# Folded weights of the first stage: batch element 1's sum on ScalarE and GpSimd, loads split over two queues

**Trace summary.** One profiled execution on the slowest core, in us unless ns is written; L12 is line 12 of the kernel. 1 busy time (PEld: TensorE's weight loads), 2 busy tenths in 40 slices (PEclk: granted clock), 3 DMA queues, 4 the chain that ended last, 5 costly groups with the idle time before them and its releaser, 6 DMA issues.

```text
span 473.0 us, 6388 instructions
## 1 busy us (share of the span) xinstructions
PE 457.4 (97%) x2056; PEld 376.1 (80%) x2056; DVE 365.1 (77%) x465; ACT 326.3 (69%) x622; POOL 297.8 (63%) x294
## 2 busy tenths in 40 slices
PE   5899999999999999999999999999999999998995
PEld 4687888888888888888888888888888888785874
DVE  2797766888887776667868888877768787899876
ACT  5448467777787667766677777776667767887652
POOL 0068575776767766667766668676675676669710
PEclk9999999999999999999999999999999999999999
DMA  6950030075310654004022040120400000000043
GB/s 139 357 195 2 0 103 31 1 185 84 90 45 0 172 94 108 30 2 134 0 63 71 2 133 2 47 87 1 133 1 0 1 1 1 1 0 1 1 77 103
DMA packets 58641, 29.54 MB, mean 62 GB/s; under 512 B 40560, under 2 KB 52464, under 8 KB 58608
## 3 DMA queue, kind: packets, MB, share of 16 engines
q1 hardware_dynamic: 58064, 28.60, 22.5%
q10 hardware_dynamic: 544, 0.52, 0.3%
HBM read 27.02 MB, written 2.10 MB: 62 GB/s over the span
## 4 chain that ended last, share of the span: by engine, by line
PE 89%; DVE 5%; DMA 1%; ACT 1%; issue 1%; SPq 1%; DVEq 0%
PE bank L798 21%; PE bank L732 18%; PE bank L738 18%; PE bank L734 18%; PE bank L801 10%; PE bank L700 2%; DMA l_nat<-in_L_cond_weight_dram 1%; DVE g_f L1018 1%; PE bank L680 1%; DVE h_lo L1025 1%; DVE w_nat L888 1%; SPq L260 1%; DVE t_lo L976 1%; PE bank L811 0%; ACT t_hi L476 0%
## 5 line engine op out<-in xcount | busy, mean ns | idle before, releaser
L738 PE MATMUL bank<-t_lo,gu_hi 128*128 128x512 f32 x392 | 152.9, 390 | 0.6 <-DVE t_lo L976 0.4
L732 PE MATMUL bank<-t_hi,gu_hi 128*128 128x512 f32 x392 | 153.1, 391 | 0.3 <-ACT u_f L521 0.3
L734 PE MATMUL bank<-t_hi,gu_lo 128*128 128x512 f32 x392 | 152.6, 389 | 0.0
L1025 DVE TENSOR_TENSOR h_lo<-g_f,h_hi 128x512 fp32r<-128x512 f32 x112 | 114.4, 1021 | 36.0 <-ACT h_hi L547 35.9
L547 ACT ACTIVATE h_hi<-g_f 128x512 fp32r<-128x512 f32 x112 | 70.4, 630 | 45.6 <-DVE g_f L1013 34.7
L798 PE MATMUL bank<-h_hi,dn_lo 128*128 128x512 f32 x224 | 87.8, 392 | 2.4 <-DVE h_lo L1025 2.4
L402 POOL TENSOR_TENSOR gu_lo<-s_f,gu_hi 128x512 fp32r<-128x512 f32 x56 | 73.7, 1317 | 24.8 <-ACT gu_hi L502 24.8
L738 PEld LDWEIGHTS bank<-t_lo,gu_hi 128*128 128x128 f32 x392 | 73.6, 188 | 17.2 <-DVE t_lo L976 1.3
L798 PE MATMUL bank<-h_hi,dn_hi 128*128 128x512 f32 x224 | 87.2, 389 | 0.0
L732 PEld LDWEIGHTS bank<-t_hi,gu_hi 128*128 128x128 f32 x392 | 73.6, 188 | 16.4 <-ACT u_f L521 0.8
L734 PEld LDWEIGHTS bank<-t_hi,gu_lo 128*128 128x128 f32 x392 | 73.6, 188 | 15.1
(11 more groups left out here) (108 smaller groups left out, 591.4 us busy)
## 6 DMA issues: line engine op xcount, KB each, us to landing
raw_gu<-n_L_cond_skill_gate_dram SPq DMA_DIRECT2D x8, 512.0 KB, 4.1
raw_gu<-in_L_cond_skill_up_dram SPq DMA_DIRECT2D x8, 512.0 KB, 5.5
raw_dn<-n_L_cond_skill_down_dram SPq DMA_DIRECT2D x8, 512.0 KB, 6.4
l_nat<-in_L_cond_weight_dram SPq DMA_DIRECT2D x4, 512.0 KB, 6.2
x_nat<-in_x_dram SPq DMA_DIRECT2D x4, 512.0 KB, 9.8
raw_gu<-_L_cond_shared_gate_dram SPq DMA_DIRECT2D x4, 512.0 KB, 5.4
raw_gu<-in_L_cond_shared_up_dram SPq DMA_DIRECT2D x4, 512.0 KB, 6.2
raw_dn<-_L_cond_shared_down_dram SPq DMA_DIRECT2D x4, 512.0 KB, 7.1
```

What stands on the lines that cost most here:

```text
L732: nc.tensor.matmul(bank[:, :], gu_hi[:, n % 2, a, w, :], t_hi[b][:, t, :], start=start, stop=False, skip_group_check=True)
L734: nc.tensor.matmul(bank[:, :], gu_lo[:, n % 2, a, w, :], t_hi[b][:, t, :], start=False, stop=False, skip_group_check=True)
L738: nc.tensor.matmul(bank[:, :], gu_hi[:, n % 2, a, w, :], t_lo[b][:, t, :], start=False, stop=True, skip_group_check=True).then_inc(made, 1)
L1025: nc.vector.tensor_tensor(h_lo[:, t, :], g_f[:, t, :], h_hi[:, t, :].bitcast(F32), ALU.subtract).then_inc(hlo_ok, 1)
```

**Old kernel.**

| what | before |
|---|---|
| median of 3 runs | 475.2 us (474.6 to 475.32) |
| profiled execution, its own time | 474.92 us |
| its span | 473.0 us |
| PE busy | 457.4 us (97%) |
| DVE, ACT, POOL busy | 365.1, 326.3, 297.8 us |
| PE busy from 54.3 to 465 us | 408.07 of 410.70 us |
| PE busy from 35.5 to 41 us | 4.79 of 5.50 us |
| granted TensorE clock, every stretch | 1.00 |

**Task.**

```python
x = x + x @ W_base.T + b_base + 2.0 * lora(x, As, Bs, cond)   # W0_b = W_base + 2 * sum_e cond[b,e] Bs[e] As[e]
x = x + x @ (sum_g cond[b,g] * weight[g] * mask).T + bias     # W1_b = mask * sum_g cond[b,g] weight[g]
x = x + sum_{e in top2(cond[b])} w_e * mlp(x, skill_e) + mlp(x, shared)   # gelu(x Wg) * (x Wu) @ Wd
x = x + silu(x Wup.T + bu) * (x Wgate.T + bg) @ Wdown.T + bd  # expert argmax(cond[b])
```

**Modification.**

- Element 1's sum leaves TensorE: ScalarE scales each expert's weights (eight times 128x512), GpSimd adds them (seven times 128x512); TensorE transposes the sum once (`w1t(1)`).
- Both sums are masked after the transpose, by VectorE, with the transposed mask. The sum of element 0 stays on VectorE, in PSUM.
- TensorE adds the identity and, for element 0, the base weights (`w0`) instead of VectorE.
- The expert weights come in eight loads instead of four; the low-rank B is loaded over ScalarE's queue; `cond_er`, loaded in 4-byte pieces, is replaced by a small mask (`emask`) and a reduction; x of element 1 and the first half of the first MLP weights are loaded earlier.
- Two warming products (`open_bank`) go; x2's four blocks are waited for one by one; `copy_u3(0)` and `seed(1)` move ahead on ScalarE.

The diff, cut to its core:

```diff
@@ sync
-            load_l1(0)
-            for k in range(KD):
-                sp.dma_start(bs_nat[:, k, :, :], ...).then_inc(s_bs, 16)
-            load_l1(1)
...
-                    sp.dma_start(cond_er[:, b:b + 1], bass.AP(cond.tensor, b * G, [[1, G], [0, R], [1, 1]])
...
+            for g in range(G):
+                if g == 2:
+                    sp.dma_start(as_nat[:, :], ...).then_inc(s_as, 16)
+                if g == 6:
+                    sp.dma_start(wb[:, :, :], ...).then_inc(s_wb, 16)
+                load_l1(g)
             sp.dma_start(mask_nat[:, :, :], ...).then_inc(s_mask, 16)
             load_x(0, 0)
...
+            load_x(0, 1)
+            load_shared_gu(0, slice(0, QW // 2), s_rgu[0])
+            load_x(1, 0)
+            load_x(1, 1)
+            load_shared_gu(0, slice(QW // 2, QW), s_rgu0b)
+            load_shared_dn(0)
+            load_shared(1)
@@ gpsimd
+            for g in range(1, G):
+                pool.wait_ge(w1_part, g + 1)
...
+                nc.gpsimd.tensor_tensor(w1_nat1, first, w1_part_f(g), ALU.add).then_inc(w1_sum[1], 1)
             weights(0)
@@ scalar
-            for g in range(G):
-                nc.scalar.activation(diag[:, g, :], ident[:, :], ACT.Copy, scale=cond_r[:, 1, g:g + 1]
-                                     ).then_inc(diag_ok, 1)
+            def scale_l1(g):
+                act.wait_ge(s_l1[g], 16)
+                if g >= 4:
+                    act.wait_ge(w1_sum[1], max(1, g - 4))
+                nc.scalar.activation(w1_part_f(g), l1_nat[:, g, :, :].rearrange("p k d -> p (k d)"), ACT.Copy,
+                                     scale=cond_r[:, 1, g:g + 1]).then_inc(w1_part, 1)
+# order: scale 0, 1; as_w; bs_t; scale 2, 3; Exp; Gelu (table); scale 4, 5; w0i of element 0;
+#        scale 6; mask_t; scale 7; xt_high(0, 0); m_high(0); xt_high(0, 1)
@@ tensor
-            for g in range(4):
-                w1_sum(g)
...
+            w0(1)
+            w0(0)
+            pe.wait_ge(s_mask, 16)
+            # four transposes of the mask
+            w1t(0)
+            xt(0, 0)
+            pe.wait_ge(w0_ok, 1)
+            m_product(0)
+            pe.wait_ge(s_b0, 16)
+            be(0)
+            x2(0, 0, 0)
+            w1t(1)
+            pe.wait_ge(w0_ok1, KD)
+            xt(0, 1)
+            x2(0, 0, 1)
+            x2(0, 1, 0)
+            x2(0, 1, 1)
-            for g in range(6, G):
-                w1_sum(g)
-            for c in range(CH):
-                x2(0, c)
...
-            open_bank(b_ps[0])
             m1(0)
@@ vector
-            nc.vector.tensor_tensor(w1_nat[:, :, :], w1_nat[:, :, :], mask_nat[:, :, :], ALU.mult
...
+            def w1_mask(b):
+                dve.wait_ge(w1t_tp[b], 1)
+                dve.wait_ge(maskt_ok, 1)
+                for k in range(KD):
+                    nc.vector.tensor_tensor(w1it[:, k, b, :], w1t_bank(b)[:, k * D:(k + 1) * D], mask_t[:, k, :],
+                                            ALU.mult).then_inc(w1_masked[b], 1)
+                    dve.wait_ge(w1_masked[b], k + 1)
+                    nc.vector.tensor_tensor(w1it[:, k, b, k * P:(k + 1) * P], w1it[:, k, b, k * P:(k + 1) * P],
+                                            ident[:, :], ALU.add).then_inc(w1i_ok[b], 1)
```

More of the change, by code:

```diff
@@ L92, in cond_residual_stack @@
         cond_r = sb("cond_r", [P, B, G])
-        cond_er = sb("cond_er", [P, B])
+        emask = sb("emask", [P, G])
+        cond_e = sb("cond_e", [P, B, G])
         lora_s = sb("lora_s", [P, B])
@@ L146, in cond_residual_stack @@
         tp_ps = banks[6:8]
-        s_cond, s_er, s_bs, s_as, s_wb, s_mask, s_b0, s_b1 = (
-            sem(n) for n in ("cond_in", "er_in", "bs_in", "as_in", "wb_in", "mask_in", "b0_in", "b1_in"))
+        s_cond, s_bs, s_as, s_wb, s_mask, s_b0, s_b1 = (
+            sem(n) for n in ("cond_in", "bs_in", "as_in", "wb_in", "mask_in", "b0_in", "b1_in"))
         s_x = [[sem(f"x_in{b}{c}") for c in range(CH)] for b in range(B)]
-        s_l1 = [sem(f"l1_in{n}") for n in range(G // 2)]
+        s_l1 = [sem(f"l1_in{g}") for g in range(G)]
         s_rgu = [sem(f"raw_gu_in{n}") for n in range(QPP)]
+        s_rgu0b = sem("raw_gu_in0b")
         s_rdn = [sem(f"raw_dn_in{n}") for n in range(QPP)]
@@ L155, in cond_residual_stack @@
         s_bias = [sem(f"l3_bias_in{b}") for b in range(B)]
-        zeroed, ident_ok, diag_ok, wbi_ok, loras_ok, asw_ok = (
-            sem(n) for n in ("zeroed", "ident_ok", "diag_ok", "wbi_ok", "loras_ok", "asw_ok"))
-        w1n_sum, w1n_masked, w1n_ok, w1t_tp = (sem(n) for n in ("w1n_sum", "w1n_masked", "w1n_ok", "w1t_tp"))
+        zeroed, ident_ok, emask_ok, conde_ok, loras_ok, asw_ok = (
+            sem(n) for n in ("zeroed", "ident_ok", "emask_ok", "conde_ok", "loras_ok", "asw_ok"))
+        w1_part = sem("w1_part")
+        w1_sum = [sem(f"w1_sum{b}") for b in range(B)]
+        w1t_tp = [sem(f"w1t_tp{b}") for b in range(B)]
+        w1_masked = [sem(f"w1_masked{b}") for b in range(B)]
+        w1i_ok = [sem(f"w1i_ok{b}") for b in range(B)]
         bst_tp, bst_ok, maskt_tp, maskt_ok = (sem(n) for n in ("bst_tp", "bst_ok", "maskt_tp", "maskt_ok"))
         xt_tp, xt_hi, xt_lo = (sem(n) for n in ("xt_tp", "xt_hi", "xt_lo"))
-        w0_mm, w0_ok, w1_mm, w1_masked, w1_ok, w1b_ok, warm = (
-            sem(n) for n in ("w0_mm", "w0_ok", "w1_mm", "w1_masked", "w1_ok", "w1b_ok", "warm"))
+        w0_mm, w0_ok, w0_mm1, w0_ok1, warm = (sem(n) for n in ("w0_mm", "w0_ok", "w0_mm1", "w0_ok1", "warm"))
         m_mm, mhi_ok, mlo_ok, be_mm, be_ok = (sem(n) for n in ("m_mm", "mhi_ok", "mlo_ok", "be_mm", "be_ok"))
@@ L198, in m_bank, with w1_part_f, w1t_bank, w0_bank @@
             return banks[5] if b == 0 else banks[4]
+        w1_nat1 = u_f[:, 0, 0, :]
+        def w1_part_f(g):
+            return g_f[:, g % 4, :]
+        def w1t_bank(b):
+            return banks[4] if b == 0 else banks[7]
+        def w0_bank(b):
+            return banks[1 + 2 * b]
         def be_bank(b):
@@ L232, in gu_loaded @@
             q = n // 2
+            if q == 0:
+                return (s_rgu0b if n else s_rgu[0]), 32
             if q < NQUAD:
@@ L257, in _, with load_l1 @@
             sp.dma_start(cond_r[:, :, :], bass.AP(cond.tensor, 0, [[0, P], [G, B], [1, G]])).then_inc(s_cond, 16)
[L259 to L262, removed]
+            def load_l1(g):
+                sp.dma_start(l1_nat[:, g, :, :], l1_w[g, :, :].rearrange("(k p) d -> p k d", p=P)
+                             ).then_inc(s_l1[g], 16)
             def load_x(b, c):
@@ L266, in load_x, with load_shared_gu, load_shared_dn, load_shared @@
                              ).then_inc(s_x[b][c], 16)
-            load_l1(0)
-            for k in range(KD):
-                sp.dma_start(bs_nat[:, k, :, :], lora_b[:, k * P:(k + 1) * P, :].rearrange("e p r -> p e r")
-                             ).then_inc(s_bs, 16)
-            load_l1(1)
-            with nc.allow_non_contiguous_dma(reason="columns"):
-                for b in range(B):
-                    sp.dma_start(cond_er[:, b:b + 1], bass.AP(cond.tensor, b * G, [[1, G], [0, R], [1, 1]])
[L276 to L279, removed]
+            def load_shared_gu(slot, part, loaded):
+                lo = slot * QW + part.start
+                cols = slice(lo, lo + part.stop - part.start)
+                for a, w in ((0, sh_gate), (1, sh_up)):
+                    sp.dma_start(raw_gu[:, slot, a, :, part],
+                                 w[:, cols].rearrange("(k p) c -> p k c", p=P)).then_inc(loaded, 16)
+            def load_shared_dn(slot):
+                cols = slice(slot * QW, (slot + 1) * QW)
+                sp.dma_start(raw_dn[:, slot, :, :],
+                             sh_down[cols, :].rearrange("(j p) d -> p j d", p=P)).then_inc(s_rdn[slot], 16)
+            def load_shared(slot):
+                load_shared_gu(slot, slice(0, QW), s_rgu[slot])
+                load_shared_dn(slot)
+            for g in range(G):
+                if g == 2:
+                    sp.dma_start(as_nat[:, :], lora_a.rearrange("e r c -> (e r) c")).then_inc(s_as, 16)
+                if g == 6:
+                    sp.dma_start(wb[:, :, :], w_base.rearrange("(k p) d -> p k d", p=P)).then_inc(s_wb, 16)
+                load_l1(g)
             sp.dma_start(mask_nat[:, :, :], l1_mask.rearrange("(k p) d -> p k d", p=P)).then_inc(s_mask, 16)
-            sp.dma_start(wb[:, :, :], w_base.rearrange("(k p) d -> p k d", p=P)).then_inc(s_wb, 16)
             load_x(0, 0)
-            load_x(0, 1)
             with nc.allow_non_contiguous_dma(reason="columns"):
@@ L304, in load_expert @@
                              ).then_inc(s_rdn[slot], 16)
-            for slot in range(QPP):
-                load_shared(slot)
-            for c in range(CH):
-                load_x(1, c)
             def load_l3(b):
@@ L369, in _ @@
                                     base=0, pattern=[[-1, P]], channel_multiplier=1).then_inc(ident_ok, 1)
```

(253 more changed lines are left out.)

34 lines of the change are left out of this document (3 added, 31 removed).

**Predicted.** The prediction took the kernel to be bound by when TensorE's stream becomes dense, from about 41 us, plus the work behind it. Gains of 4.2 + 1.0 less 1.2 gave about 4 us, so 471.2 us (467.0 to 474.2).

**Outcome.** The edit cost 0.95% of the run time.

The changed kernel takes 479.75 us (median of 5 runs, 478.78 to 480.87) against 474.91 us before; the ratio is 1.0095, with an interval of 1.0076 to 1.0114. The profiled execution took 479.75 us, its span is 477.7 us.

What follows compares the result with a forecast made beforehand.

Steps and rivals of the forecast that it cites:

- The step that failed: Whole kernel: time is the moment TensorE's stream becomes dense, about 41 us, plus the work behind; the change acts only ahead.
- The way to a slower kernel that the prediction allowed for: First stage: ScalarE and GpSimd in series deliver late, TensorE is slow, x2 ends after 31 us; 477 us; slower 0.08.
- The gain of the first stage: Ahead of the dense stream: x2 of element 0 starts near 19.5 us and ends near 26.7 us, 4.2 us earlier.
- 1 us more behind it: Gain from the warming products and an earlier copy_u3, about 1 us on top of the 4.2 us.
- ScalarE's and GpSimd's parts: First stage: ScalarE's work puts the transposed mask near 16 us; GpSimd's seven additions of 1.3 us end near 18 us.
- a TensorE that starts slowly: M_0 and the first x2: an idle TensorE starting slowly loses 1 to 2 us; 1.2 us taken off the sum.

**Why the prediction was wrong.**

The prediction was 471.2 us (467.0 to 474.2), faster with a chance of 0.86. It came out at 479.75 us against 474.91.

**The step that failed** is the one on which the whole sum stands: that the time is the moment at which TensorE's stream becomes dense, plus the work behind it, and that the change acts only ahead of that moment. The work behind it became 6.5 us longer. The change swaps one small tensor for two others, and this moves t, the moving operands of the later gate and up products, by 64 bytes against their weights in SBUF. The step of the dense stream, from the start of one matmul to the start of the next, went from 226.7 to 230.5 ns, over some 1,800 matmuls. With nothing but 64 unused bytes put into the kernel before, it took 483.07 us instead of 475.7 and had the same 230.5 ns; with 192 unused bytes put into the changed kernel, which bring the operands back to the same remainder modulo 256 bytes, it took 473.6 us at 226.7 ns. With the operands back in place, the diff's own operations taken together made the kernel faster. The way to a slower kernel that the prediction allowed for, x2 of element 0 ending after 31 us, is not what happened: it ended at 28.1.

**How the distance acts** was only argued. The trace shows that the weights of the next matmul are loaded while the present one reads its moving operand. Timeline of the changed kernel (start us, us; PEld is the weight load):

```profile
40.77 0.39 PE L794 MATMUL bank<-t_hi,gu_hi 128*128 128x512 f32 x1
40.77 0.19 PEld L796 LDWEIGHTS bank<-t_hi,gu_lo 128*128 128x128 f32 x1
```

Load and matmul start together, so two reads of SBUF run side by side, and their distance could decide whether they meet. In line with this, twelve matmuls of x2 of element 1 took 2.72 us in both kernels: there moving operand and matrix M had moved together. The Trainium skill, page "TensorE: Matmul & The Clock Gate", section "Step-by-step: what each phase is for", has TensorE read the two through independent ports, so that loading the next weights takes no read bandwidth from the running matmul. If the two reads do meet here, the measurement differs from that, and it decides; the runs show the dependence on distance, not which part of the chip makes it.

**The gain of the first stage was there, but smaller.** Forecast was x2 of element 0 from 19.5 to 26.7 us, 4.2 us earlier than before, and 1 us more behind it. Measured: from 20.65 to 28.1 us, 2.8 us earlier, and a lead of 1.8 us when x2 of element 1 starts. ScalarE's and GpSimd's parts came as forecast (mask at 16.3 us, last addition at 18.5 us).

The prediction took off 1.2 us for a TensorE that starts slowly, at M_0 and the first x2. The slow start came, but elsewhere. TensorE's matmuls of 128x256 started 427 ns apart until 13.3 us and 216 ns apart after that, with a granted clock of 1.00 in both stretches, while M_0 starts only at 17.4 us. These are the matmuls for the low-rank and base weights, and ScalarE waits for them ahead of the mask. Timeline of the changed kernel:

```profile
14.57 0.60 ACT L520 ACTIVATE w0i<-bank 128x512 f32<-128x512 f32 x1 [1.65 <-PE bank L696]
```

In the trace of the changed kernel with 192 unused bytes the shorter step came 2 us earlier, at 11.4 us; there the mask was ready at 15.2 us and x2 began at 19.86. The other two traces of the changed kernel with tensors moved fall in line: step at 12.0 us, x2 at 20.14; step at 13.4, x2 at 20.80. So part of the gain hangs on when TensorE leaves its slow start, about 0.9 us between these traces. What sets that moment they do not show.

Behind x2 the forecast was a further 1 us of gain; instead a new wait took back 1 us. Waits of TensorE in the changed kernel from 17 to 60 us (in total, times, longest; the second line is M_0's and lies ahead of x2):

```profile
PE bank L800 <- DVE t_lo L1046: 2.0, 2, 1.6
PE bank L724 <- DVE w1it L972: 1.4, 2, 1.1
```

The same view before:

```profile
PE bank L738 <- DVE t_lo L976: 0.4, 1, 0.4
PE bank L732 <- ACT u_f L521: 0.3, 1, 0.3
```

And what VectorE and GpSimd did ahead of the longest of these waits, 1.6 us, timeline of the changed kernel:

```profile
30.34 1.73 POOL L440 TENSOR_TENSOR gu_lo<-s_f,gu_hi 128x512 fp32r<-128x512 f32 x1
30.86 1.77 DVE L1038 TENSOR_TENSOR x_nat<-x_f 128x512 f32<-128x512 f32 x1
...
32.04 1.71 POOL L450 TENSOR_TENSOR t_lo<-x_f,t_hi 128x512 fp32r<-128x512 f32 x1
...
32.55 1.76 DVE L1046 TENSOR_TENSOR t_lo<-x_nat,t_hi 128x512 fp32r<-128x512 f32 x1
```

Timeline of the kernel before, the same two operations of VectorE, with GpSimd idle until 34.71 us:

```profile
33.97 0.68 DVE L968 TENSOR_TENSOR x_nat<-x_f 128x512 f32<-128x512 f32 x1
34.57 0.68 DVE L976 TENSOR_TENSOR t_lo<-x_nat,t_hi 128x512 fp32r<-128x512 f32 x1
34.71 1.70 POOL L412 TENSOR_TENSOR t_lo<-x_nat,t_hi 128x512 fp32r<-128x512 f32 x1 [3.20 <-ACT t_hi L486]
```

The new order has GpSimd at work where it had waited 3.2 us, and VectorE takes 1.77 us for what took 0.68. By the Trainium skill, page "SBUF — State Buffer", section "SBUF: two separate sides", an operation of VectorE with two inputs in SBUF and one of GpSimd that reads SBUF take turns for a whole instruction. The trace agrees: each of the two long VectorE operations ends 0.56 us after the GpSimd operation that began before it. The kernel before has such a meeting too, a VectorE operation of 1.71 us at 30.35 us, but TensorE did not wait for that one. This was read from the traces and not tried by itself.

Freed of the slow pace, the change is worth 473.6 against 474.91 us, 0.4% (interval 0.23 to 0.57%), about a third of the gain forecast. The medians mix granted clocks, though: five of the ten executions with the 192 unused bytes averaged 0.996 or less, and five of the nineteen of the kernel before. Those at 0.998 or more have medians of 472.45 and 474.86 us. That is 2.4 us, near the 2.6 us between the two traces and about six tenths of the forecast.

**What to carry to other kernels.**

A tensor that is added, dropped or resized moves all that are allocated behind it, so compare the pace of an untouched dense stretch (matmuls per 100 us) before looking for a cause in the change itself. In this kernel moving operands and weights 64 bytes apart modulo 256 cost 1.4 to 1.5% of the whole time, 128 bytes apart about 1.7%, and an unused tensor of the right size gave it back. So try to keep all operands of TensorE's inner loop at one remainder modulo 256; other distances, and other loops than float32 products with 512 columns, were not tried. When work is handed to TensorE early in a kernel, count it at the slow step (427 ns here, not 216). When work is handed to GpSimd, ask which VectorE operations with two inputs it will now run beside.

**What had not been expected of the hardware.**

- The step of back-to-back matmuls with 512 columns depends on the distance of their operands in SBUF: 226.7 ns at 0 modulo 256 bytes, 230.5 ns with t, the moving operands of most products, 64 bytes off and 231.7 ns with t 128 bytes off, at a granted clock of 1.00 each time. The single steps then repeat a pattern between 224 and 241 ns instead of 226 and 227.
- The disturbance seems to outlast the pair that causes it. In the changed kernel h (the hidden tiles) and dn (their weights) had not moved, yet their matmuls, mixed among the products, took 233 to 234 ns (h_hi on either half of dn); where twelve of them followed one another, the last nine went at 226 to 227. The kernel before shows a like pattern where TensorE turns from the sums to x2 of element 0: the first steps take 314, 231, 236, 228, 233 and 230 ns, and the later ones 226 or 227.
- With the layout mended, the changed kernel's ten times spread over 2.6 us: those whose granted clock averaged 0.998 or more took 472.35 to 473.38 us, those at 0.996 or less 473.81 to 474.94. The kernel before parts in the same way, 474.59 to 475.78 against 476.36 to 478.49 us. What decides between them stays open.
